# Graph network of four layers on one core: the first loads split, ScalarE's row sums rearranged, factors through PSUM

**Trace summary.** One profiled execution on the slowest core, in us unless ns is written; L12 is line 12 of the kernel. 1 busy time (PEld: TensorE's weight loads), 2 busy tenths in 40 slices (PEclk: granted clock), 3 DMA queues, 4 the chain that ended last, 5 costly groups with the idle time before them and its releaser, 6 DMA issues.

```text
span 992.5 us, 8383 instructions
## 1 busy us (share of the span) xinstructions
PE 950.0 (96%) x2758; PEld 464.8 (47%) x2758; DVE 734.7 (74%) x1158; ACT 219.0 (22%) x813; POOL 177.7 (18%) x104
## 2 busy tenths in 40 slices
PE   3898999999999999999999999999979999999997
PEld 1344444444445455454554444444434444444477
DVE  2577887777887766777667777777778977887774
ACT  0446544566311011110111000000015111101112
POOL 1667766865300000000000000000003000000000
PEclk9999999999999999999999999999999999999999
DMA  9999999999999998888978999999975799999900
GB/s 235 322 318 323 291 303 298 274 260 273 285 301 351 340 310 257 275 258 269 307 250 270 302 304 305 300 312 306 298 244 170 243 347 322 294 295 280 304 11 22
DMA packets 155707, 273.73 MB, mean 276 GB/s; under 512 B 6000, under 2 KB 34704, under 8 KB 155664
## 3 DMA queue, kind: packets, MB, share of 16 engines
q1 hardware_dynamic: 79936, 137.34, 46.9%
q10 hardware_dynamic: 75328, 135.31, 44.5%
q0 software_dynamic: 400, 0.54, 0.2%
HBM read 271.07 MB, written 2.10 MB: 275 GB/s over the span
## 4 chain that ended last, share of the span: by engine, by line
PE 76%; DMA 8%; DVE 6%; ACT 4%; ACTq 3%; issue 2%; POOL 0%; DVEq 0%
PE agg L907 68%; DMA raw<-in_adj 8%; DVE turned L666 3%; PE agg L874 3%; ACT projected L417 2%; PE y L973 2%; ACTq L257 2%; ACTq L281 1%; ACT odd L464 1%; PE y_own L989 1%; PE y_own L942 1%; PE y L971 1%; DVE stats L724 0%; PE rows_turned L981 0%; PE own_turned L930 0%
## 5 line engine op out<-in xcount | busy, mean ns | idle before, releaser
L666 DVE STREAM_TRANSPOSE turned<-raw 128x1024 f32<-128x1024 f32 x496 | 601.0, 1232 | 212.2 <-PE agg L907 139.6
L907 PE MATMUL agg<-turned,odd 128*128 128x512 f32 x960 | 421.9, 595 | 1.8 <-ACT odd L519 1.1
L907 PEld LDWEIGHTS agg<-turned,odd 128*128 128x128 f32 x960 | 179.3, 191 | 212.0 <-issue 203.6
L907 PE MATMUL agg<-turned,even 128*128 128x512 f32 x512 | 227.7, 602 | 9.4 <-DMA even<-in_x 9.0
L907 PE MATMUL agg<-turned,projected 128*128 128x512 f32 x512 | 220.6, 592 | 0.0
L364 POOL TENSOR_TENSOR projected<-raw 128x1024 f32<-128x1024 f32 x64 | 149.0, 2362 | 86.8 <-DMA raw<-in_adj 44.3
L907 PEld LDWEIGHTS agg<-turned,even 128*128 128x128 f32 x512 | 97.4, 193 | 127.8 <-issue 112.5
L907 PEld LDWEIGHTS agg<-turned,projected 128*128 128x128 f32 x512 | 97.0, 190 | 120.5 <-issue 120.3
L417 ACT ACTIVATE projected<-projected 128x256 f32<-128x256 f32 x256 | 102.4, 403 | 12.9 <-POOL projected L364 10.7
L405 POOL TENSOR_TENSOR even<-even,normed_t 128x512 f32<-128x512 f32 x7 | 8.9, 1265 | 499.1 <-ACT normed_t L506 499.1
L458 ACT ACTIVATE std<-var_eps 128x4 f32<-128x4 f32 x30 | 6.2, 205 | 257.0 <-DVE var_eps L732 257.0
(11 more groups left out here) (123 smaller groups left out, 320.4 us busy)
## 6 DMA issues: line engine op xcount, KB each, us to landing
raw<-in_adj SPq DMA_DIRECT2D x114, 1024.0 KB, 14.5
raw<-in_adj ACTq DMA_DIRECT2D x114, 1024.0 KB, 16.2
raw<-in_adj SPq DMA_DIRECT2D x20, 512.0 KB, 14.0
raw<-in_adj ACTq DMA_DIRECT2D x20, 512.0 KB, 15.3
raw<-in_adj SPq DMA_DIRECT2D x16, 256.0 KB, 8.7
raw<-in_adj ACTq DMA_DIRECT2D x16, 256.0 KB, 9.5
out<-even SPq DMA_DIRECT2D x28, 64.0 KB, 13.6
even<-in_x SPq DMA_DIRECT2D x8, 128.0 KB, 12.2
```

What stands on the lines that cost most here:

```text
L666: done = nc.vector.transpose(turned[:, p % TURNED_RING].rearrange("p b (g r) -> p g b r", g=GROUPS), squares)
L907: last = nc.tensor.matmul(agg[:, k % 2, :], operand, turned[:, p % TURNED_RING, b, :], start=n == 0 and b == 0, stop=n == PAIRS - 1 and b ...
```

**Old kernel.**

| | us |
|---|---|
| median of 3 runs (lowest, highest) | 993.03 (991.73, 1000.73) |
| profiled execution: its own time / its span | 994.32 / 992.5 |
| TensorE matmul busy | 950.0 (96%) |
| VectorE / ScalarE / GpSimd busy | 734.7 / 219.0 / 177.7 |
| TensorE idle for x rows (`even<-in_x`), 3 times | 9.0 |
| first adjacency transpose begins at | 15.88 |
| first matmul of layer 0 begins at | 18.00 |
| adjacency and x read over the span | 271.07 MB, 275 GB/s |

**Computes.**

```python
# x: 4096 x 128, adj: 4096 x 4096, all float32; LN is a layer norm over the features, no affine
deg0 = adj.sum(1) + beta
x = LN(x + ((adj @ x + beta[:, None] * x) / deg0[:, None]) @ kernel + bias)     # layer 0, DEGREE
x = LN(x + relu(concat([x, adj @ x]) @ W.T + b))                                # layer 1, CONCAT
h = adj @ (x @ W2) + b2                                                          # layer 2, BATCHNORM
x = LN(x + leaky_relu(gamma * (h - h.mean(0)) * rsqrt(h.var(0) + 1e-5) + shift, 0.2))
x = LN(x + x @ W_self + (adj @ x / clip(adj.sum(1), 1)[:, None]) @ W_neigh)      # layer 3, SAGE
```

**Patch.** The first two slabs' halves are loaded in transfers of 8 row groups instead of 16, the quadrants taken by turns. In layer 0 ScalarE sums the rows of a chunk's second slab in two halves, one on each side of the root; among the pairs of chunk 1 it copies the sums of chunk 1 before it normalizes chunk 0, and in later chunks the normalization comes behind the sums and the load. The layer-0 factors are worked out with intermediate values in PSUM (a free part of `rows_turned`) and copied to SBUF.

```diff
--- before.py
+++ after.py
@@ -249,12 +249,16 @@
             if held < CHUNKS * SLABS:
                 engine.wait_ge(rows_folded, FOLDS * (held + 1))
 
-        def load_part(engine, i, q, h):
+        def row_sets(i):
+
+            return (slice(0, GROUPS // 2), slice(GROUPS // 2, GROUPS)) if i < SLABS else (slice(0, GROUPS),)
+
+        def load_part(engine, i, q, h, groups=slice(0, GROUPS)):
 
             k, t = divmod(i, SLABS)
             a, s = divmod(k % CHUNKS, BLOCK_SET)
             half = slice(HALF * h, HALF * (h + 1))
-            engine.dma_start(raw[lanes(q), i % RAW_RING, :, half], adj_slabs[a, s, slab_part(k, t), q][:, :, half],
+            engine.dma_start(raw[lanes(q), i % RAW_RING, groups, half], adj_slabs[a, s, slab_part(k, t), q][:, groups, half],
                              ).then_inc(slab_loaded[i % RAW_RING] if h else half_loaded[i], 16)
 
         def load_slab(engine, i, quadrants):
@@ -262,8 +266,9 @@
             a, s = divmod(k % CHUNKS, BLOCK_SET)
             if i <= HALVED:
                 for h in range(2):
-                    for q in quadrants:
-                        load_part(engine, i, q, h)
+                    for groups in row_sets(i):
+                        for q in quadrants:
+                            load_part(engine, i, q, h, groups)
                     if k == 0:
                         load_x(engine, slab_part(k, t), h, quadrants)
             else:
@@ -299,12 +304,14 @@
             return (y[:, :], own_turned[:, :], rows_turned[:, 0, :], rows_turned[:, 1, :])[b][:, 0:FEATURES]
 
         def half_slab(engine, i):
-            engine.wait_ge(half_loaded[i], LOAD)
+            engine.wait_ge(half_loaded[i], LOAD * len(row_sets(i)))
 
         def whole_slab(engine, i):
             if i <= HALVED:
                 half_slab(engine, i)
-            engine.wait_ge(slab_loaded[i % RAW_RING], LOAD * (i // RAW_RING + (BLOCK_SET if i // SLABS == LAST else 1)))
+
+            loads = i // RAW_RING + len(row_sets(i % RAW_RING))
+            engine.wait_ge(slab_loaded[i % RAW_RING], LOAD * (loads + (BLOCK_SET - 1 if i // SLABS == LAST else 0)))
 
         def store_quarter(engine, b, quadrants):
             engine.wait_ge(quarter_normed, b + 1)
@@ -407,8 +414,8 @@
 
         @block.scalar
         def _(act):
-            def sum_rows(c, t, loading=None):
-                for f in range(FOLDS):
+            def sum_rows(c, t, loading=None, of=range(FOLDS)):
+                for f in of:
                     act.wait_ge(rows_folded, FOLDS * (SLABS * c + t) + f + 1)
                     if t == 0 and f == 0 and c >= 2:
                         act.wait_ge(degree_done, c - 1)
@@ -543,14 +550,22 @@
             sum_rows(0, 0, loading=2)
             sum_rows(0, 1, loading=3)
             for c in range(1, CHUNKS):
-                copy_agg(DEGREE, c - 1)
+                if c != 2:
+                    copy_agg(DEGREE, c - 1)
                 sum_rows(c, 0, loading=HALVED if c == 1 else None)
                 copy_degrees(c - 1)
                 load(SLABS * c + 3)
+                sum_rows(c, 1, of=range(FOLDS // 2))
                 root(DEGREE, c - 1)
-                normalize(DEGREE, c - 1)
-                sum_rows(c, 1)
-                load(SLABS * c + 4)
+                sum_rows(c, 1, of=range(FOLDS // 2, FOLDS))
+                if c == 1:
+
+                    copy_agg(DEGREE, c)
+                    normalize(DEGREE, c - 1)
+                    load(SLABS * c + 4)
+                else:
+                    load(SLABS * c + 4)
+                    normalize(DEGREE, c - 1)
                 if c == CHUNKS - 1:
                     place_w1()
 
@@ -745,17 +760,18 @@
             def factors(layer, c):
                 e = CHUNKS * layer + c
                 dve.wait_ge(std_ready, norm_count(layer, c))
-                if layer == BATCHNORM:
-                    row_factors(e % 2, scale_of(layer, c), slice(0, BLOCK_SET), norm_ready)
+                if layer in (DEGREE, BATCHNORM):
+                    row_factors(e % 2, scale_of(layer, c), slice(0, BLOCK_SET), norm_ready, layer)
                     return
                 refine(scale_of(layer, c), std[:, e % 2, :], var_eps[:, e % 2, :], newton[:, e % 2, :])
                 nc.vector.scalar_tensor_tensor(out=minus_mean[:, e % 2, :], in0=mean_var[:, e % 2, :, 0], scalar=-1.0,
                                                in1=scale_of(layer, c), op0=ALU.mult, op1=ALU.mult).then_inc(norm_ready, 1)
 
-            def row_factors(parity, to, blocks, done):
+            def row_factors(parity, to, blocks, done, layer=BATCHNORM):
 
                 count = blocks.stop - blocks.start
-                inverse, result = (sums[:, BLOCK_SET * i:BLOCK_SET * i + count] for i in range(2))
+                of = sums[:, 0:2 * BLOCK_SET] if layer == BATCHNORM else rows_turned[:, 1, 3 * BLOCK_SET:5 * BLOCK_SET]
+                inverse, result = (of[:, BLOCK_SET * i:BLOCK_SET * i + count] for i in range(2))
                 refine(result, std[:, parity, blocks], var_eps[:, parity, blocks], newton[:, parity, blocks], inverse)
                 nc.vector.tensor_copy(to, result)
                 nc.vector.scalar_tensor_tensor(out=minus_mean[:, parity, blocks], in0=mean_var[:, parity, blocks, 0],
```

**Estimate beforehand.** The prediction took TensorE to bound the kernel (busy 950.0 of 992.5 us), leaving only its layer-0 idle time to gain. It summed 3.83 + 0.4 + 0.3 = 4.5 us, so 988.5 us, 8 times in 10 between 984.5 and 993.0.

**After the run.** Run time went down by 1.2%.

| | before | changed |
|---|---|---|
| median, us (lowest to highest, 4 runs each) | 992.38 (990.70 to 1000.73) | 981.80 (980.78 to 983.26) |
| profiled execution: its own time / span, us | 994.32 / 992.5 | 983.26 / 981.5 |
| TensorE / VectorE busy, us | 950.0 / 734.7 | 948.5 / 734.5 |
| first transpose / first matmul of layer 0, us | 15.88 / 18.00 | 12.91 / 14.91 |

By the medians the changed kernel is 10.6 us faster (ratio 0.989); the ratio estimated from all these runs is 0.9875, with a 95% interval of 0.9826 to 0.9924. When the changed kernel was timed again beside later experiments, it took 982.50 us against 990.96 (ratio 0.991, 0.9882 to 0.9939). TensorE's busy time fell by 1.5 us only, so most of the gain is its idle time.

The account below looks back on a forecast made before the run.

Parts of the forecast that it names:

- the PSUM operands gain about 0 us, as VectorE is not the limit: Layer-0 factors on VectorE: operands in PSUM shorten steps such as the 1.19 us one on four columns; about 0 us gained.
- the transfers cap the gain, so of the later 2.33 us little stays: Layer 0, later chunks: adjacency transfers are close behind, TensorE can come some 4 us earlier before starving; 0.4 us counted.
- the 3.83 us wait for agg_t (ScalarE's copy of a chunk's sums) goes away: Chunk 1 of layer 0: copying the sums before the normalization removes TensorE's wait; 3.83 us gained.
- smaller transfers gain 0.3 us: First loads: smaller transfers carry the same bytes through busy queues; 0.3 us gained, with doubt on both sides.
- The way to a slower kernel: Layer 0: twice as many issues delay x rows about 1 us in three places, unmoved adjacency stream swallows ScalarE's gain; 996 us.

**Why the kernel became faster by more than was predicted.**

The forecast was 988.5 us within 984.5 to 993.0; the kernel takes 981.80 against 992.38 (ratio 0.9875, 0.9826 to 0.9924), and 982.50 against 990.96 when timed again. Both timings lie below the range. The direction was right, the size was not: 8.5 to 10.6 us instead of 4.5.

**The main cause.** ScalarE's new order and the PSUM operands pay mostly together. With these two parts and the old loads the kernel took 982.89 us where the one before took 990.96, 8.1 us less. With ScalarE's order alone it took 992.32 against 993.56, with the PSUM operands alone 991.98 against 994.41, and taking the PSUM operands out of the changed kernel made it 989.50, 7.0 us slower than its 982.50 of another round, and 5.3 us slower than a kernel of the same round, 984.25, that differs from the changed one in the order of its first transfers. The kernel before held ScalarE's row sums back behind root and normalization, and so GpSimd's folds (its additions on each slab, for the degrees) too: 34.2 us of waiting in layer 0, which kept GpSimd idle just when VectorE worked out the factors. The new order releases the folds. Factor steps with both operands in SBUF then wait for them, up to 8.96 us for four columns, and TensorE stood 7.02 us for its next pair; with one operand in PSUM the step takes 0.16 us beside the same folds. So the PSUM operands do not take much from the kernel before; they keep what the new order brings, about 4.6 us in the later chunks where the forecast had 0.4, from being lost to a new stop.

**The step "the PSUM operands gain about 0 us, as VectorE is not the limit"** failed. It looked at a 1.19 us step in the trace before and priced what it costs there. It should have asked why this step took 1.19 us and the one ahead of it 1.05, when the two behind it took 0.16, and what GpSimd, released by the same change, would be doing at that moment. That step ended at 79.93 + 1.19 = 81.12 us, within 0.03 us of the end of GpSimd's addition beside it at 79.83 + 1.26 = 81.09. With ScalarE's order alone, the forecast's 4.2 us for it came out as 1.2.

**The step "the transfers cap the gain, so of the later 2.33 us little stays"** failed too; it is the mis-sized term of the sum. ScalarE's part was put at 3.83 + 0.4 = 4.2 us. Between the weights products of chunks 2 and 7 the kernel before took 148.9 us, the changed one 144.3, and all 4.6 us stayed: the three waits of 2.33 us that the forecast listed, one more of 1.31 us at 269.42 that it had not looked as far as, and about 1 us more (4.6 - 3.64), of which 4 x 0.11 are the four products themselves, which ran 1.16 us after a wait and 1.05 without. The transfers were not a fixed wall. They can start only when a raw buffer is folded as well as transposed, and with the folds earlier they landed earlier: VectorE's wait at a chunk's second slab fell from 6.28 us at 185.73 to 3.74 at 176.52. ScalarE's order is not the only way to these 4.6 us: with the new loads alone the later waits were gone too, in the one execution profiled.

**The step "the 3.83 us wait for agg_t (ScalarE's copy of a chunk's sums) goes away"** was right of the wait and wrong of the time. In the first profile of the change 3.34 us of waiting for VectorE came in its place: ScalarE was occupied with issuing loads until 73.6 us, then summed half a slab, so its root came at 78.22 and VectorE, in program order, stood 3.14 us for it before it could transpose on. With the old loads, beside the two other parts, TensorE's wait for VectorE there was 1.79 us.

**The step "smaller transfers gain 0.3 us"** came out near the measured 0.4 us of medians (982.89 without, 982.50 with them), but for no reason it gave. The start did become faster, by 3.0 us at the first transpose (12.91 against 15.88), and it took small pieces and turns together: with small transfers not sent by turns the first transpose stayed at 16.22 us, and the kernel before sends its larger ones by turns already. Against the changed kernel with the old loads, the lead at the weights product of chunk 0 was 3.7 us in one profile and 2.7 in the other; at that of chunk 1 none was left in the first and 1.8 us in the second. Between 60 and 70 us the changed kernel's transfers ran at 237 GB/s, against 277 with the old loads; that this lull is what ate the lead is read from the trace and was not tried by itself. Alone, without the other two parts, the loads were worth 4.8 us (988.72 against 993.56): they and ScalarE's order take away some of the same waits, so their gains do not add up. Why small pieces by turns raise the rate (155 GB/s against 107 without turns in the first 8 us, 327 against 295 in the next 17) stays open.

**The way to a slower kernel** (more issues hold the x rows back by 1 us each) did not come: TensorE's idle time for x rows fell from 9.0 to 4.6 us.

The Trainium skill, "SBUF — State Buffer", section "Who interferes with whom", says that a VectorE instruction with two SBUF inputs contends with a GpSimd instruction that reads SBUF. It says that one with at most one SBUF input, "outside the 2-port perf modes" (in which VectorE uses both of its ports for one tensor), does not. This case's traces agree as to the factor steps: 8.96 us against 0.16 us for the same step, and 0.14 us for the reciprocal beside the same folds. But a TENSOR_SCALAR on four columns with one SBUF input was held for 3.49 and 4.01 us by folds when ScalarE's order was changed alone; whether it ran in such a mode no trace shows. The same page says that whoever comes first keeps the shared pair "for the whole instruction". Here the step was held over the rest of one fold and three more behind it (four folds, 9.26 us), and elsewhere for one, 2.27 us; on the length the measurement decides.

**What to carry to other kernels.**

A small VectorE operation that takes microseconds in a trace is a sign: look at what GpSimd runs at that time, and count the operation's SBUF inputs. Steps with two were held longest here (8.96 us), but a TENSOR_SCALAR with a single one was held too (up to 4.02 us). When one part of a change releases an engine, price the other parts in the schedule that will then hold, not in the old one; here two parts that brought 1.2 and 2.4 us alone brought 8.1 together. And before calling a stream of transfers a wall, look at what frees its buffers.

**What the runs showed of the hardware that was not expected.**

- A VectorE step of 128x4 with both inputs in SBUF, issued 0.3 us after GpSimd began four folds in a row, lasted 8.96 us and ended within 0.03 us of the last of them, in two kernels; single holds of 2.27 and 2.28 us, about one fold of 2.36, were seen as well. With one input in PSUM no such step took longer than 0.2 us in the kernels that had it so.
- A TENSOR_SCALAR of 128x4 with one input in SBUF and a constant took 3.49 and 4.01 us beside two folds and ended with them (3.48 and 4.02 us in the changed kernel without the PSUM operands), where it takes 0.17 us alone.
- The order and size of 32-partition transfers together changed the rate of the first 8 us: 154 to 158 GB/s when each queue alternated between two quadrants in pieces of 8 row groups, 107 GB/s when it sent the same pieces quadrant after quadrant, and 109 to 114 GB/s in three profiles and 107 in a fourth when it alternated in pieces of 16 row groups. The mechanism wasn't found.
